# Attention: the causal mask of the maxima moved from a TensorE product to a fused add-and-maximum on VectorE

**Profile.** How to read it: one execution, slowest core, us unless ns; L and a number is a source line. 1 busy time by engine, 2 the same in 40 slices (tenths; PEclk the granted TensorE clock), 3 DMA queues, 4 the chain that set the end, 5 groups by cost and what they waited for, 6 DMA issues and landing times. The chain is left out here.

```text
span 928.8 us, 25838 instructions
## 1 busy us (share of the span) xinstructions
PE 777.4 (84%) x7480; PEld 568.2 (61%) x7481; DVE 654.5 (70%) x1745; ACT 680.6 (73%) x1501; POOL 563.4 (61%) x668
## 2 busy tenths in 40 slices
PE   4889999117898999999999999999999767999980
PEld 4756777115555766676666766676666566677760
DVE  3858888466976777677777777777777257788873
ACT  2356777225789999999999999999999633677761
POOL 3357776221067786768676876778678625577751
PEclk9999999658999999999999999999999955899995
DMA  9111111442022132312231223213220081111115
GB/s 278 43 33 46 45 45 42 105 122 70 6 63 62 31 72 62 73 32 53 62 73 35 50 62 73 51 33 73 63 68 12 1 254 32 35 46 45 47 35 144
DMA packets 50369, 59.85 MB, mean 64 GB/s; under 512 B 8513, under 2 KB 30289, under 8 KB 50321
## 3 DMA queue, kind: packets, MB, share of 16 engines
q1 hardware_dynamic: 45328, 49.03, 20.6%
q0 software_dynamic: 4992, 10.23, 4.1%
HBM read 25.22 MB, written 8.26 MB: 36 GB/s over the span
## 5 line engine op out<-in xcount | busy, mean ns | idle before, releaser
L1057 POOL TENSOR_TENSOR at_Pl<-at_Pf,at_Ph 128x512 f16<-128x512 f32 (+3 forms) x384 | 345.6, 918 | 125.9 <-ACT at_Ph L1106 123.1
L1099 ACT ACTIVATE at_Pf<-at_bank,lnscale,at_unscale 128x512 f32<-128x512 f32 (+3 forms) x384 | 259.4, 676 | 37.1 <-PE at_bank L1228 22.0
L1368 DVE TENSOR_REDUCE at_mx<-at_bank 128x1 f32<-128x512 f32 (+3 forms) x384 | 200.8, 552 | 55.2 <-PE at_bank L1204 42.9
L1106 ACT ACTIVATE at_Ph<-at_Pf 128x512 f16<-128x512 f32 (+3 forms) x384 | 197.9, 525 | 0.0
L1243 PE MATMUL at_bank<-at_V,at_Ph 128*128 (+1 forms) x1152 | 147.9, 193 | 12.5 <-POOL at_Pl L1057 10.3
L1245 PE MATMUL at_bank<-at_V,at_Ph 128*128 (+1 forms) x1152 | 145.6, 193 | 0.0
L1247 PE MATMUL at_bank<-at_V,at_Pl 128*128 (+1 forms) x1152 | 144.6, 195 | 0.0
L1220 PE MATMUL at_bank<-at_QQ,at_KK 128*128 128x512 f16 (+3 forms) x384 | 126.5, 330 | 13.9 <-ACT at_Pf L1099 13.5
L1243 PEld LDWEIGHTS at_bank<-at_V,at_Ph 128*128 128x128 f16 x1152 | 108.6, 98 | 44.3 <-POOL at_Pl L1057 24.1
L1224 PE MATMUL at_bank<-at_QM,at_KM 128*128 128x512 f16 (+3 forms) x384 | 125.4, 326 | 0.9 <-DVE at_QM L1398 0.9
L1201 PE MATMUL at_bank<-at_KK,at_QQ 128*128 128x512 f16 (+3 forms) x384 | 113.3, 330 | 5.3 <-DVE at_mx L1368 5.2
(11 more groups left out here) (238 smaller groups left out, 1618.3 us busy)
## 6 DMA issues: line engine op xcount, KB each, us to landing
at_KK<-at_KH SPq DMA_DIRECT2D x64, 128.0 KB, 2.4
f_W<-in_L_ffn_W_dram SPq DMA_DIRECT2D x2, 2048.0 KB, 15.3
f_Yk<-y_rows SPq DMA_DIRECT2D x8, 512.0 KB, 6.0
at_QQ<-at_QH SPq DMA_DIRECT2D x32, 128.0 KB, 2.3
at_QQ<-at_QL SPq DMA_DIRECT2D x32, 128.0 KB, 2.4
at_QM<-at_QH SPq DMA_DIRECT2D x32, 128.0 KB, 2.2
at_KM<-at_KL SPq DMA_DIRECT2D x32, 128.0 KB, 2.4
xn_rows<-f_xn SPq DMA_DIRECT2D x4, 512.0 KB, 10.7
```

The costliest lines, as they stand in the source:

```text
L1057: pool.tensor_tensor(Pl[:, t % RP, 0:cols], Pf[:, t % RF, 0:cols], Ph[:, t % RP, 0:cols], ALU.subtract).then_inc(pl_done, 1)
L1099: act.activation(Pf[:, t % RF, 0:cols], ps_st[t % 2][:, o:o + cols], ACT.Exp, bias=c["lnscale"][:, 0:1], scale=unscale[:, 0:1]).then_inc(e ...
L1106: act.activation(Ph[:, (t - 1) % RP, 0:cols], Pf[:, (t - 1) % RF, 0:cols], ACT.Copy).then_inc(ph_done, 1)
L1368: dve.tensor_reduce(mx[:, k0 // 512, i:i + 1], ps_mx[t % 2][:, 0:cols], AX.X, ALU.max).then_inc(mx_done, 1)
```

**Starting point.**

- median of 3 runs: 930.16 us (929.82 to 930.77)
- profiled execution: own time / span: 930.6 us / 928.8 us
- PE busy: 777.4 us (84%)
- VectorE (DVE) busy: 654.5 us (70%)
- ScalarE (ACT) busy: 680.6 us (73%)
- GpSimd (POOL) busy: 563.4 us (61%)
- reductions of maxima (L1368): x384, 200.8 us busy, 231.1 to 717.0 us

**Computes.**

```python
att = jnp.einsum('bqhd,bkhd->bhqk', q, k) * scale
causal = jnp.tril(jnp.ones((Tx, Tx), dtype=bool))
att = jnp.where(causal, att, -jnp.inf)
att = jax.nn.softmax(att, axis=-1)
y = jnp.einsum('bhqk,bkhd->bqhd', att, v)
```

**Modification.** The mask product on PE goes. For a chunk that ends on the diagonal VectorE runs `tensor_tensor_reduce`: it adds a bf16 row of constants from SBUF (`maskrow`, the triangle in its last 128 columns, zero before), takes the maximum along the row into the accumulator output, and writes the sums as bf16 to `mx_masked`. An empty instruction with a wait stands ahead of it, for the buffer. The other four chunks of a slot keep `tensor_reduce`. GpSimd makes `maskrow` once, with two instructions more.

```diff
+    pool_eng.memset(c["maskrow"][:, :], 0.0).then_inc(made, 1)
...
+    pool_eng.affine_select(out=c["maskrow"][:, :], in_=c["maskrow"][:, :], compare_op=ALU.is_ge,
+                           fill=NEG, base=512 - P, pattern=[[-1, 512]], channel_multiplier=1).then_inc(made, 1)
...
+        mx_masked = sb("mx_masked", [P, 2, 512], BF16)
...
             wait(pe, mx_done, k - 1)
-            wide = cols
-            diag = k0 + cols == (i + 1) * P
-            last = pe.matmul(ps_mx[t % 2][:, 0:wide], QQ[g][s][:, i * P:(i + 1) * P], KK[g][s][:, k0:k0 + wide],
-                             start=True, stop=not diag, skip_group_check=diag)
-            if diag:
-                last = pe.matmul(ps_mx[t % 2][:, cols - P:cols], c["identb"][:, :], c["negmask"][:, :],
-                                 start=False, stop=True, skip_group_check=True)
-            last.then_inc(mx_ps, 1)
+            pe.matmul(ps_mx[t % 2][:, 0:cols], QQ[g][s][:, i * P:(i + 1) * P], KK[g][s][:, k0:k0 + cols],
+                      start=True, stop=True).then_inc(mx_ps, 1)
...
             dve.wait_ge(mx_ps, k + 1)
-            dve.tensor_reduce(mx[:, k0 // 512, i:i + 1], ps_mx[t % 2][:, 0:cols], AX.X, ALU.max).then_inc(mx_done, 1)
+            if k0 + cols == (i + 1) * P:
+                wait(dve, mx_done, k - 1)
+                dve.nop(nofuse=True)
+                dve.tensor_tensor_reduce(out=mx_masked[:, t % 2, 0:cols], in0=ps_mx[t % 2][:, 0:cols], in1=c["maskrow"][:, 512 - cols:512],
+                                         scale=1.0, scalar=2 * NEG, op0=ALU.add, op1=ALU.max,
+                                         accum_out=mx[:, k0 // 512, i:i + 1]).then_inc(mx_done, 1)
+            else:
+                dve.tensor_reduce(mx[:, k0 // 512, i:i + 1], ps_mx[t % 2][:, 0:cols], AX.X, ALU.max).then_inc(mx_done, 1)
```

More of the change, by code:

```diff
@@ L60, in make_constants @@
     pool_eng.memset(c["eye"][:, :], 0.0).then_inc(made, 1)
+    pool_eng.memset(c["maskrow"][:, :], 0.0).then_inc(made, 1)
     pool_eng.memset(c["lnscale"][:, :], math.log(P_SCALE)).then_inc(made, 1)
-    pool_eng.wait_ge(made, 15)
+    pool_eng.wait_ge(made, 16)
     pool_eng.affine_select(out=c["eye"][:, :], in_=c["eye"][:, :], compare_op=ALU.not_equal,
@@ L75, in make_constants @@
     pool_eng.memset(c["sel3"][0:3, :], 1.0).then_inc(made, 1)
-    pool_eng.wait_ge(made, 16)
+    pool_eng.affine_select(out=c["maskrow"][:, :], in_=c["maskrow"][:, :], compare_op=ALU.is_ge,
+                           fill=NEG, base=512 - P, pattern=[[-1, 512]], channel_multiplier=1).then_inc(made, 1)
+    pool_eng.wait_ge(made, 17)
     pool_eng.affine_select(out=c["eye"][:, :], in_=c["eye"][:, :], compare_op=ALU.not_equal,
@@ L79, in make_constants @@
     pool_eng.memset(c["scanmask"][:, :].rearrange("p (e t) -> p e t", e=E)[:, :, 0:1], 0.0).then_inc(made, 1)
-CONSTANTS_MADE = 23
+CONSTANTS_MADE = 25
 def ffn_phase(nc, tag, c, w, X, scratch, x_in=None, x_out=None):
@@ L1512, in program @@
                  identb=sb("identb", [P, P], BF16), negmask=sb("negmask", [P, P], BF16),
-                 eye=sb("eye", [P, QT]), lnscale=sb("lnscale", [P, 1]))
+                 eye=sb("eye", [P, QT]), maskrow=sb("maskrow", [P, 512], BF16), lnscale=sb("lnscale", [P, 1]))
         X = sb("X", [P, NT, D])
```

**Estimate beforehand.** The prediction took PE and ScalarE together to set attention's pace. From 930.2 us it took off 5 us for PE's lost mask products and added 7 us for VectorE's extra work: 932 us, range 924 to 943.

**Outcome.** The kernel needs nearly the same time, 0.27% less.

| | before | after |
|---|---|---|
| median (7 runs each) | 930.25 us (929.82 to 931.58) | 927.53 us (926.85 to 929.13) |
| ratio after / before | | 0.9973, 95% interval 0.9963 to 0.9983 |
| profiled execution, own time / span | 930.6 / 928.8 us | 929.13 / 927.4 us |
| one pair (two slots) in the steady stretch | 30.30 us | 30.13 us |
| first to last shift of the queries | 253.06 to 720.41: 467.35 us | 254.10 to 718.38: 464.28 us |

The kernel is faster by 2.7 us, 0.27%. The slots alone account for it: the operation that puts the shifts into the queries (`shift_rows`) runs once a slot, and from its first to its last start the slots take 3.1 us less. What stands ahead of them moves by 1.0 us in this execution, which is within the spread of the runs.

What follows compares the result with a forecast made beforehand.

Steps and rivals of the forecast that it cites:

- 0.2 us more per fused operation on VectorE: 256 maxima in the slots: second operand, written output, accumulator and empty instruction cost 1.6 us a slot, 51 us of VectorE.
- 0.2 us a slot on the path: First eight of a slot's twelve steps: PE waits longer for VectorE's reduction, score products stand still too, 7 us in all.
- PE's saving: 256 mask products leave PE, eight a slot: 14 us at most, a third to a half counted, 5 us.
- The saving of 14 us: Upper bound on PE for the removed mask products, 0.05 us each in the stream, 0.43 us a slot.
- two busy engines set the pace: Attention, 350 to 650 us: ScalarE busy 93 us of every 100, PE 93 to 94, VectorE some 28% idle.
- The way to the other side: VectorE's slack takes all extra work, PE's saving counts fully in ScalarE's waits: about 922 us; faster by over 0.2%: 0.36.

**Why the prediction was wrong.**

The change moves a causal mask from 256 short products on PE to a fused add-and-maximum on VectorE. It was forecast at 932 us, slower than the 930.2 before; it measured 927.53 us against 930.25, ratio 0.9973 (0.9963 to 0.9983), faster. The time lay within the range of 924 to 943 us, on the other side of no change. The main cause is PE's lost work, of which about a fifth reached the end time, while VectorE's new work cost nothing there.

**The step that failed: 0.2 us more per fused operation on VectorE, 51 us in all, of which 7 us on the path.** Measured: 3.1 us more busy time in the whole kernel, and none on the path. The estimate took a two-input operation of 750 ns as the nearest row, and then added the accumulator's read and the empty instruction one behind the other. (Its 0.2 us a slot on the path are 6.4 us over 32 slots and not 7, and a slot takes 15.1 us and not 14.5; neither decides the sign.) The fused operation takes 684 ns for 128x512, the plain reduction 686. The read takes 82 ns, but starts before the main operation's row ends, and the next operation with it, so that the fused form holds VectorE about 8 ns longer than the reduction does; in a stretch where VectorE never rests, ten maxima, seven of them fused, with the work between them took 17.63 us after and 17.60 before. With the fused operation added and the mask products kept, the kernel took 930.58 us beside 930.7, ratio 1.0007 (0.9996 to 1.0018), so VectorE's side costs at most 1.7 us and none that can be told. The Trainium skill's VectorE: DVE Perf Modes, under Two Vector instructions with no wait between them, says that an operation which also writes its accumulator is two instructions; the trace agrees, with 256 reads beside 256 fused operations. The Trainium skill's VectorE: DVE Perf Modes, under Why PSUM operands drop a tier, says that an fp32 operand from PSUM holds VectorE to its slowest mode. The equal durations of 684 and 686 ns agree with it.

**PE's saving: a third to a half was to count, 5 us.** The saving of 14 us (256 times 0.054) was right as an upper bound: in the stream a 512-column product and the mask product behind it take 0.27 us until the next starts, without the mask product 0.22. But 5 us of it on the path were too much: with the mask products taken from PE and nothing added on VectorE, the kernel took 927.63 us, 3.1 us less than the kernel before beside it, ratio 0.9958 (0.9945 to 0.9972). That is a fifth of the 14 us, and it is the main cause of the measured outcome: the whole gain is PE's. With both terms as they were measured, 3.1 us off and nothing on, the prediction's sum would have given 927 us.

**Where the other four fifths went.** Into waits, mostly PE's for VectorE's maxima: its weight loads wait for them 17.7 us in 400 against 11.4, and 17.5 us with the plain reduction and no mask products. These 6.3 us are about two thirds of what 400 us lose of the saving (an estimate: 13.2 pairs with 0.86 us of mask products each, of which 0.17 us came back). The timelines show what stands behind these waits. A chain runs through all engines at the start of the slot that prepares the next pair: ScalarE copies the high part of the weights, VectorE forms their low part and reduces the 384-column chunk, PE then computes the next maxima, the values and the projection, and only after these the scores that ScalarE's exponential waits for. Before the change:

```profile
497.32 0.78 ACT L1099 ACTIVATE at_Pf<-at_bank,lnscale,at_unscale 128x512 f32<-128x512 f32 x1
498.00 0.41 ACT L1115 ACTIVATE at_wqk_h<-at_wqk 128x256 fp32r<-128x256 f32 x1
...
498.44 0.64 DVE L1349 TENSOR_TENSOR at_wqk_l<-at_wqk,at_wqk_h 128x256 fp32r<-128x256 f32 x1 [0.51 <-ACT at_wqk_h L1115]
...
499.01 1.74 DVE L1368 TENSOR_REDUCE at_mx<-at_bank 128x1 f32<-128x384 f32 x3
...
499.61 0.39 PE L1201 MATMUL at_bank<-at_KK,at_QQ 128*128 128x512 f16 x1
...
501.38 0.46 ACT L1099 ACTIVATE at_Pf<-at_bank,lnscale,at_unscale 128x128 f32<-128x128 f32 x1
...
505.05 0.78 ACT L1099 ACTIVATE at_Pf<-at_bank,lnscale,at_unscale 128x512 f32<-128x512 f32 x1 [0.47 <-PE at_bank L1224]
```

The same chain with the mask products taken away alone:

```profile
496.71 0.41 ACT L1115 ACTIVATE at_wqk_h<-at_wqk 128x256 fp32r<-128x256 f32 x1
...
497.15 0.65 DVE L1343 TENSOR_TENSOR at_wqk_l<-at_wqk,at_wqk_h 128x256 fp32r<-128x256 f32 x1 [0.56 <-ACT at_wqk_h L1115]
...
497.72 1.74 DVE L1362 TENSOR_REDUCE at_mx<-at_bank 128x1 f32<-128x384 f32 x3
...
498.32 0.10 PEld L1199 LDWEIGHTS at_bank<-at_KK,at_QQ 128*128 128x128 f16 x1 [0.36 <-DVE at_mx L1362]
...
500.10 0.46 ACT L1099 ACTIVATE at_Pf<-at_bank,lnscale,at_unscale 128x128 f32<-128x128 f32 x1 [0.33 <-PE at_bank L1222]
```

From the copy of the weights to the exponential: 3.38 us before, 3.39 us without the mask products, and 3.39 us after the change (497.30 to 500.69). Without the mask products PE reached the maximum earlier and waited 0.36 us for the reduction. A second chain follows at once: ScalarE writes the first queries' high part, VectorE their low part, which frees the bank for PE's third projection product, and the scores come behind it. ScalarE's rows after the change:

```profile
496.62 0.78 ACT L1103 ACTIVATE at_Pf<-at_bank,lnscale,at_unscale 128x512 f32<-128x512 f32 x1
...
501.35 0.68 ACT L1128 ACTIVATE at_QH<-at_bank,at_qkscale 128x512 f16<-128x512 f32 x1
...
504.36 0.78 ACT L1103 ACTIVATE at_Pf<-at_bank,lnscale,at_unscale 128x512 f32<-128x512 f32 x1 [0.53 <-PE at_bank L1222]
```

3.01 us, against 3.00 before (502.05 to 505.05). So a quarter of a pair, from the first exponential of that slot (497.32 us before, 496.62 after) to this one, takes 7.73 and 7.74 us, whether the mask products in it are there or not. The medians over the twelve middle pairs are 7.72 and 7.73 us, and with every mask product issued twice it is 7.74 us in the pairs in which PE's loop does not return.

**Where the fifth that counts comes from.** From two steps between exponentials in each pair, in which PE arrives last and has a mask product ahead of the scores. The larger one stands in the pair's second slot, from the second exponential to the third, before and then after:

```profile
515.24 0.67 ACT L1099 ACTIVATE at_Pf<-at_bank,lnscale,at_unscale 128x384 f32<-128x384 f32 x1 [0.41 <-PE at_bank L1228]
...
516.75 0.56 ACT L1099 ACTIVATE at_Pf<-at_bank,lnscale,at_unscale 128x256 f32<-128x256 f32 x1 [0.32 <-PE at_bank L1228]
```

```profile
514.50 0.67 ACT L1103 ACTIVATE at_Pf<-at_bank,lnscale,at_unscale 128x384 f32<-128x384 f32 x1 [0.41 <-PE at_bank L1226]
...
515.90 0.56 ACT L1103 ACTIVATE at_Pf<-at_bank,lnscale,at_unscale 128x256 f32<-128x256 f32 x1 [0.21 <-PE at_bank L1226]
```

Before, two mask products stand in this step (515.13 and 515.40 us). It takes 1.51 us with them, 1.40 without and 1.62 with each of them twice (medians). The step behind the first slot's sixth exponential has one mask product and takes 1.94, 1.89 and 1.99 us. So these three of a pair's sixteen mask products count in full, 0.17 us, which is the whole gain of the pair; the other thirteen bring nothing to the pair's end.

**The bound itself: two busy engines set the pace.** That PE and ScalarE were 93% busy was true, but neither was the limit by its amount of work. With the exponentials of the widest chunks halved, ScalarE lost 35.6 us of work and the kernel 11.3 us (919.03 us, ratio 0.9881). In that kernel the mask products were worth 4.9 us instead of about 3, 0.29 us a pair instead of 0.18: part of PE's time was hidden under ScalarE, part under the chains. The quarter of a pair measured above took 7.52 us there, with the mask products and without: the lighter ScalarE shortened it by 0.2 us, the lighter PE by nothing. How the rest of the 30.3 us of a pair divides between the two was not taken apart further. The chain through the projection was read from the timelines; no kernel with a third projection bank was tried.

**The way to the other side** had named the right mechanism for VectorE, its extra work in its slack, but let PE's saving count fully in ScalarE's waits, which hardly moved (26.2 us in 400 before, 26.3 after), and gave 922 us. That number is not its own sum either: 14 us in full would be 916.

**What to carry to other kernels.**

Price a fused operation by the row of the plain operation that it replaces on the same operands, and let its short follow-up instructions overlap until a row says otherwise: adding them end to end turned a free move into a forecast loss. Where two engines are above 90% busy and hand work round, an engine's saving counts by a fraction (here a fifth to a third); compare stretches between two fixed events in both traces, because a stretch whose length does not move is one that this engine does not set, and a step that shrinks by exactly the work taken out shows where it does.

**What the runs showed of the hardware.**

- An empty instruction with its wait ahead of an operation lets VectorE start later when it sits idle: 0.37 us from PE's product to the start instead of 0.26, and 0.45 with a second wait. None of it that can be told reached the end time here.
- PE's loop of two pairs ran with next to no instruction fetches, but with 32 short products more it did not: the instruction queue carried 55 packets in 400 us instead of 5, PE stood for 2.8 to 3.2 us at each of the six returns, and the kernel took 959.78 us instead of 930.7 although the products themselves account for about 4.5 us. That it is the loop that is fetched again is inferred. The Trainium skill's Runtime: NRT & Kernel Launch, under Instruction fetch mechanics, says that a taken branch to instructions outside the loaded window waits for their fetch; the packets and the wait at the loop's return agree. The same section of the Trainium skill's Runtime: NRT & Kernel Launch has that window as two pages of 256 instructions; here the measurement decides, since the kernel before went round a loop of about 1400 products and weight loads (an estimate: 23.2 a us from 350 to 450 us, 60.6 us a round) with 5 packets in 400 us.
